# Preparing the projection weights one part per four tiles, and starting the first batch's cache reads one at a time

## The chip, the cores and the metric

The kernel runs on one core of a Trainium2 chip. The metric is the device time of one execution in microseconds (us); a lower time is better. Times of the kernel before: 2635.72, 2637.14 and 2640.85 us, median 2637.14 us.

## The reference

Two layers are computed on x, of 64 sequences by 32 positions by 512 features. What matters here is the first half of the second layer, an attention over new and cached keys:

```python
q = einsum('bsd,ed->bse', x, Wq).reshape(bsz, seqlen, 32, 128)     # Wk, Wv: 8 heads each
q, k = _rope(_rmsnorm(q, q_norm_w), pos), _rope(_rmsnorm(k, k_norm_w), pos)
kc = k_cache[block_table].reshape(bsz, 512, 8, 128)                # 16 pages of 32 keys a sequence
k_all, v_all = concatenate([kc, k]), concatenate([vc, v])
o = softmax(where(valid, q @ k_all * SCALE, -1e30)) @ v_all
x = x + ffn(o @ Wo)
```

Queries, keys and values are float32; each product is split into three products of a high and a low part. Normalization divides each head of 128 by its root mean square, and rotation mixes its two halves with tables of cosines and sines.

## The kernel before, in words

The program runs stages one after another: tables, sessions and layer 0, then `projections`, `attention`, and an output stage. The change lies in `projections` (lines 608 to 876) alone.

The 2048 rows of x are 16 tiles of 128 rows. The 6144 output columns are 12 chunks of 512: chunks 0 to 7 are queries, 8 and 9 keys, 10 and 11 values. `chunk` is the outer loop and the tile the inner one. For a tile, TensorE (PE) multiplies the four pieces of 128 features by a chunk's weights, three matmuls each (`split3`, lines 48 to 50), so 12 matmuls of 512 columns into one of four PSUM buffers `psP`.

For queries and keys a tile then goes through a chain of engines. ScalarE (ACT) squares and sums the four heads and takes the root (`norms`, lines 789 and 793). VectorE (DVE) takes the reciprocal and the three products of the rotation from `psP` (lines 849, 854, 855, 856), which frees `psP`. GpSimd (POOL) adds the products (`straight`, line 714) and multiplies by the reciprocal (`turned`, line 719). TensorE transposes `turned` (line 741) after the matmuls of the tile two further on. ScalarE copies the transposes to one of two `stage` buffers (`copy_out`, line 802), and SyncE's queue (SP) stores that to DRAM (lines 677 and 682). For values, ScalarE copies `psP` to `stage` at once (line 833) and SP stores it (line 686).

A chunk's weights come from DRAM as 1 MB into one of two `wraw` buffers (line 662). ScalarE rounds them to the high part `whi` (line 783), VectorE subtracts to get the low part `wlo` (line 842), in four parts of 128 by 512 each. Before the change, the whole of the next chunk's four parts stands at the head of a chunk's code on both engines:

```python
weights(g + 1, 1 - w, turn0 + w)      # ScalarE, line 807; VectorE likewise, line 860
...
with act.Fori(1 if peel else 0, NT // U) as k:
    for u in range(U):                # U = 4 tiles to a turn
        norms(g * (NT // U) + k, u)
        copy_out(g * (NT // U) + k, u)
```

The weights of chunk 11 are made after the last `copy_out` of the keys, those of chunks 0 and 1 before the first tile.

After the stores of the last key chunk, SP loads 16 page numbers into registers (`sp.load`, line 696), starts 16 reads of 128 KB of the first batch's cached keys into `kst0` (line 699), and only then goes to the stores of the values. After its last `turned`, POOL starts four indirect reads of cached values into `vst0` (line 730), each 128 rows of 4 KB. Each engine runs its own list in order; engines wait for each other by semaphores alone.

Of the kernel before, what the change touches and what calls it, by code (L numbers as in the profile page):

```python
# [8 lines left out]
F32 = mybir.dt.float32  # L9
F32R = mybir.dt.float32r  # L10
I32 = mybir.dt.int32
ALU = mybir.AluOpType
ACT = mybir.ActivationFunctionType
# [3 lines left out]
P = 128  # L17
B, S, D = 64, 32, 512
BT = P // S
NT = B // BT  # L20
DC = D // P
# [4 lines left out]
PAGES, PSIZE, NPP = 64, 32, 16  # L26
L = NPP * PSIZE
# [580 lines left out]
def projections(nc, t, d):  # L608

    NQ, NKC = HQ * HD // D, HK * HD // D  # L610
    NG = NQ + 2 * NKC
    U = 4
    with ExitStack() as ctx:
# [9 lines left out]
        wraw = t["wraw"]  # L623
        whi = [sb(f"whi{i}", [P, DC, D], F32R) for i in range(2)]
        wlo = [sb(f"wlo{i}", [P, DC, D], F32R) for i in range(2)]
# [33 lines left out]
        @block.sync  # L659
        def _(sp):  # L660
            def load(g, w):
                sp.dma_start(wraw[w][:], d["wqkv"][bass.ds(g, 1), :, :, :].rearrange("a p c n -> (a p) c n"))\
                    .then_inc(w_in[w], 16)

            def chunk(g, w, store):

                if not (isinstance(g, int) and g >= NG - 2):
                    sp.wait_ge(wlo_ready, g * DC + DC)
                    load(g + 2, w)
                with sp.Fori(0, NT // 2) as pair:  # L670
                    for u in range(2):
                        sp.wait_ge(stage_ready, g * NT + pair * 2 + u + 1)
                        store(g, pair * 2 + u, u)

            def queries(g, tile, u):
                dst = d["qT"].rearrange("(t j) p (g n) -> t g p j n", j=BT, g=NQ)
                sp.dma_start(dst[bass.ds(tile, 1), bass.ds(g, 1), :, :, :].rearrange("a b p j n -> (a b p) j n"),
                             stage[u][:].rearrange("p j h s -> p j (h s)")).then_inc(stored[u], 16)

            def keys(g, tile, u):  # L680
                dst = d["kTn"].rearrange("(t j) p (g n) -> t g p j n", j=BT, g=NKC)
                sp.dma_start(dst[bass.ds(tile, 1), bass.ds(g - NQ, 1), :, :, :].rearrange("a b p j n -> (a b p) j n"),
                             stage[u][:].rearrange("p j h s -> p j (h s)")).then_inc(stored[u], 16)

            def values(g, tile, u):
                sp.dma_start(d["vn"][bass.ds(tile * P, P), (g - NQ - NKC) * D:(g - NQ - NKC + 1) * D],
                             stage[u][:].rearrange("p j h s -> p (j h s)")).then_inc(stored[u], 16)

            with sp.Fori(0, NQ // 2) as pair:
                for w in range(2):  # L690
                    chunk(pair * 2 + w, w, queries)
            for w in range(2):
                chunk(NQ + w, w, keys)

            pages = [sp.alloc_register(f"page0_{k}") for k in range(NPP)]
            sp.load(pages, d["table"].rearrange("(o n) -> o n", o=1)[:, 0:NPP])
            for k in range(NPP):
                page = sp.snap(pages[k], min_val=0, max_val=PAGES - 1)
                sp.dma_start(t["kst0"][:, k, :, :].rearrange("p h n -> p (h n)"),
                             d["kT"][bass.ds(page, 1), :, :].rearrange("a p n -> (a p) n")).then_inc(t["k_in0"], 16)  # L700
            for w in range(2):
                chunk(NQ + NKC + w, w, values)
            for u in range(2):
                sp.wait_ge(stored[u], 16 * NG * NT // 2)

        @block.gpsimd
        def _(pool):
            nc.gpsimd.memset(eps[:], EPS).then_inc(eps_ready, 1)

            def body(turn, u):  # L710
                n = turn * U + u

                pool.wait_ge(parts_ready, n + 1)
                nc.gpsimd.tensor_tensor(straight[u % 2][:], straight[u % 2][:], crossed[u % 2][:], ALU.add)\  # L714
                    .then_inc(sum_ready, 1)
                if started(turn):
                    pool.wait_ge(heads_mm, n - 3)
                pool.wait_ge(sum_ready, n + 1)
                nc.gpsimd.tensor_tensor(turned[u][:], straight[u % 2][:],
                                        rstd[:, u, :].unsqueeze(2).to_broadcast([P, G4, HD]), ALU.mult)\  # L720
                    .then_inc(turned_ready, 1)

            for u in range(U):
                body(0, u)
            with pool.Fori(1, NN // U) as turn:
                for u in range(U):
                    body(turn, u)

            for c in range(L // P):
                nc.gpsimd.indirect_dma_start(t["vst0"][:, c, :], None, d["v"],  # L730
                                             bass.IndirectOffsetOnAxis(t["vrows"][:, 0, c:c + 1], 0))\
                    .then_inc(t["v_in0"], 16)
# [41 lines left out]

        @block.scalar
        def _(act):
            def weights(g, w, turn):

                act.wait_ge(w_in[w], 16 * (turn + 1))
                if started(turn):  # L780
                    act.wait_ge(proj_mm, (g - 1) * NT)
                for c in range(DC):
                    nc.scalar.activation(whi[w][:, c, :], wraw[w][:, c, :], ACT.Copy).then_inc(whi_ready, 1)

            def norms(turn, u):
                n = turn * U + u
# [17 lines left out]

            def chunk(g, w, turn0, peel):

                weights(g + 1, 1 - w, turn0 + w)
                if peel:
                    for u in range(U):
                        norms(0, u)  # L810
                        if u >= 2:
                            copy_out(0, u)
                with act.Fori(1 if peel else 0, NT // U) as k:
                    for u in range(U):
                        norms(g * (NT // U) + k, u)
                        copy_out(g * (NT // U) + k, u)

            act.wait_ge(eps_ready, 1)
            weights(0, 0, 0)
            chunk(0, 0, 0, True)  # L820
            chunk(1, 1, 0, False)
            with act.Fori(1, (NQ + NKC) // 2) as pair:
# [1 line left out]
                    chunk(pair * 2 + w, w, pair, False)  # L824
            for u in range(2):
                copy_out(NN // U, u)
            weights(NG - 1, 1, NG // 2 - 1)
            with act.Fori(NN // U, NG * NT // U) as turn:
                for u in range(U):
                    n = turn * U + u  # L830
# [5 lines left out]

        @block.vector
        def _(dve):
            def weights(g, w):
                for c in range(DC):  # L840
                    dve.wait_ge(whi_ready, g * DC + c + 1)
                    nc.vector.tensor_tensor(wlo[w][:, c, :], wraw[w][:, c, :], whi[w][:, c, :].bitcast(F32),
                                            ALU.subtract).then_inc(wlo_ready, 1)

            def norms(turn, u, tile, cos, sin):
                n = turn * U + u
                half = HD // 2
                dve.wait_ge(std_ready, n + 1)
                nc.vector.reciprocal(rstd[:, u, :], std[:, u, :]).then_inc(rstd_ready, 1)
                if not is_first(n, 2):  # L850
                    dve.wait_ge(turned_ready, n - 1)
                c = cos[:, bass.ds(tile, 1), :].to_broadcast([P, G4, HD])
                s = sin[:, bass.ds(tile, 1), :].to_broadcast([P, G4, HD])
                nc.vector.tensor_tensor(straight[u % 2][:], psP[u][:], c, ALU.mult)
                nc.vector.tensor_tensor(crossed[u % 2][:, :, 0:half], psP[u][:, :, half:HD], s[:, :, 0:half], ALU.mult)
                nc.vector.tensor_tensor(crossed[u % 2][:, :, half:HD], psP[u][:, :, 0:half], s[:, :, half:HD], ALU.mult)\  # L856
                    .then_inc(parts_ready, 1)

            def chunk(g, w, cos, sin, peel=False):
                weights(g + 1, 1 - w)  # L860
                if peel:
                    for u in range(U):
                        norms(0, u, u, cos, sin)
                with dve.Fori(1 if peel else 0, NT // U) as k:
                    for u in range(U):
                        norms(g * (NT // U) + k, u, k * U + u, cos, sin)

            weights(0, 0)
            chunk(0, 0, t["cosq"], t["sinq"], True)
            chunk(1, 1, t["cosq"], t["sinq"])  # L870
            with dve.Fori(1, NQ // 2) as pair:
                for w in range(2):
                    chunk(pair * 2 + w, w, t["cosq"], t["sinq"])
            for w in range(2):
                chunk(NQ + w, w, t["cosk"], t["sink"])
            weights(NG - 1, 1)


def attention(nc, t, d):
# [911 lines left out]
```

## Time and profile before

| | us |
|---|---|
| median of three timed executions | 2637.14 |
| lowest, highest | 2635.72, 2640.85 |
| the profiled execution's own time | 2629.62 |
| its span, from first to last instruction | 2627.8 |

The profile records one execution: for each instruction its start, duration and engine. PE is TensorE's matmuls, PEld its weight loads, DVE VectorE, ACT ScalarE, POOL GpSimd, SPq SyncE's queue. In the whole span PE is busy 2529.9 us (96%), DVE 1309.8, ACT 1331.6 and POOL 756.3 us. Starts are counted in us from the span's beginning; the projections' matmuls begin at 244.1 and end at about 875.6.

A matmul's recorded duration covers its whole way through the array, while the next one starts earlier; the pace is read from the starts.

### The profile page before, as it was taken

The page shows a single profiled execution, that of the slowest core. Times are in us where ns is not written, and L with a number is a line of the kernel's source. Part 1 is how long each engine was busy: PE and PEld are TensorE (multiplying, and loading weights), DVE is VectorE, ACT ScalarE, POOL GpSimd, SP SyncE. Part 2 cuts the span into 40 slices and gives each one's busy share as a digit, 9 for nine tenths or more (in the row PEclk, how much of TensorE's full clock was granted, in tenths as well). Part 3 has the DMA queues.
Part 4 walks back from the last instruction along what each step waited for, and adds up shares of the span by engine and source line. Part 5 has one row for each costly group of instructions (what it writes and reads, how often), then busy time and mean ns, then how long its engine had stood idle before and what let it go on. Part 6 is the DMA issues. An engine that isn't in the chain of part 4 may idle for free. (4 is left out here: it accounts for less than half of the span.)

```text
span 2627.8 us, 52317 instructions
## 1 busy us (share of the span) xinstructions
PE 2529.9 (96%) x15058; PEld 2141.9 (82%) x15058; DVE 1309.8 (50%) x3681; ACT 1331.6 (51%) x3856; POOL 756.3 (29%) x726
## 2 busy tenths in 40 slices
PE   6999999999998899999999999999999998999998
PEld 4555877778887798999999999999999887888886
DVE  5434555555540355555555555655565556333332
ACT  2223666666651455555565555656566555333331
POOL 5501777767770111121112112211221110101011
PEclk9999999999999999999999999999999999999998
DMA  3211333333333588888888888888888885232330
GB/s 118 83 56 56 96 95 95 112 93 95 96 117 134 182 276 267 271 271 276 270 275 272 279 271 272 270 277 276 274 277 268 280 302 184 89 111 96 103 104 36
DMA packets 366700, 484.73 MB, mean 184 GB/s; under 512 B 35584, under 2 KB 274432, under 8 KB 363952
## 3 DMA queue, kind: packets, MB, share of 16 engines
q1 hardware_dynamic: 310832, 315.66, 38.4%
q0 software_dynamic: 37376, 134.76, 14.7%
q10 hardware_dynamic: 18432, 33.56, 3.4%
q8 instruction: 32, 0.52, 0.1%
q14 instruction: 28, 0.23, 0.0%
HBM read 391.57 MB, written 92.27 MB: 184 GB/s over the span
## 5 line engine op out<-in xcount | busy, mean ns | idle before, releaser
L1067 PE MATMUL psS<-kst,qst 128*128 128x288 f32 (+1 forms) x2048 | 556.9, 395 | 11.6 <-DMA qst<-qT_dram 8.9
L1100 PE MATMUL psO<-pT,vst 128*128 128x128 f32 x4096 | 540.7, 275 | 0.0
L1215 DVE TENSOR_SCALAR p_sb<-p_sb,rtot 128x512 f32<-128x512 f32 x512 | 264.4, 516 | 533.6 <-PE psS L1067 531.3
L1146 ACT ACTIVATE pT<-psTp 128x512 f32<-128x512 f32 x512 | 305.6, 597 | 398.8 <-PE psTp L1085 380.5
L1100 PEld LDWEIGHTS psO<-pT,vst 128*128 128x128 f32 x4096 | 497.5, 192 | 0.0
L1132 ACT ACTIVATE p_sb<-p_sb,negm 128x544 f32<-128x544 f32 x512 | 383.1, 748 | 101.6 <-DVE negm L1202 73.3
L1067 PEld LDWEIGHTS psS<-kst,qst 128*128 128x128 f32 x2048 | 352.1, 192 | 67.5 <-DMA qst<-qT_dram 8.0
L1202 DVE CUSTOM_DVE_ANT_0 p_sb<-psS,mask 128x544 f32<-128x544 f32 x512 | 365.8, 715 | 6.4 <-PE psS L1067 6.4
L48 PE MATMUL psP<-whi,xThi 128*128 128x512 f32 x768 | 316.4, 412 | 12.8 <-ACT stage L833 9.1
L1085 PE MATMUL psTp<-ident,p_sb 128*128 128x128 f32 x2048 | 307.1, 273 | 0.0
L50 PE MATMUL psP<-whi,xTlo 128*128 128x512 f32 x768 | 302.7, 394 | 0.0
L49 PE MATMUL psP<-wlo,xThi 128*128 128x512 f32 x768 | 301.7, 393 | 0.0
L1085 PEld LDWEIGHTS psTp<-ident,p_sb 128*128 128x128 f32 x2048 | 251.9, 141 | 47.9 <-issue 0.2
L1035 POOL DMA_INDIRECT vst<-v_dram,rows x252 | 249.1, 988 | 109.9 <-issue 61.1
L1027 POOL COPY rows<-vrows 128x4 int32 (+1 forms) x63 | 11.7, 186 | 902.9 <-PE psO L1107 902.9
L789 ACT ACTIVATE squares<-psP 128x128 f32<-128x128 f32 x640 | 167.9, 277 | 190.0 <-PE psP L50 190.0
L714 POOL TENSOR_TENSOR straight<-straight,crossed 128x512 f32<-128x512 f32 x160 | 209.2, 1308 | 138.6 <-DVE crossed L856 138.6
L48 PE MATMUL psW<-wohi,oThi 128*128 128x512 f32 x512 | 206.2, 403 | 8.9 <-DVE wolo L1592 8.9
L50 PE MATMUL psW<-wohi,oTlo 128*128 128x512 f32 x512 | 200.9, 392 | 0.0
L49 PE MATMUL psW<-wolo,oThi 128*128 128x512 f32 x512 | 200.7, 392 | 0.0
L1524 ACT ACTIVATE oThi<-raw 128x256 fp32r<-128x256 f32 x256 | 85.5, 405 | 187.5 <-PE psW L50 135.7
L48 PEld LDWEIGHTS psP<-whi,xThi 128*128 128x128 f32 x768 | 145.5, 189 | 39.0 <-ACT stage L833 9.5
(183 smaller groups left out, 3325.4 us busy)
## 6 DMA issues: line engine op xcount, KB each, us to landing
kst<-kT_dram SPq DMA_DIRECT2D x1024, 128.0 KB
qT_dram<-stage SPq DMA_DIRECT2D x128, 256.0 KB, 2.3
qst<-qT_dram SPq DMA_DIRECT2D x64, 512.0 KB
oT_dram<-oT ACTq DMA_DIRECT2D x128, 256.0 KB, 3.2
raw<-oT_dram SPq DMA_DIRECT2D x32, 1024.0 KB, 6.5
wraw<-wqkv_dram SPq DMA_DIRECT2D x12, 1024.0 KB, 5.1
kTn_dram<-stage SPq DMA_DIRECT2D x32, 256.0 KB, 2.3
vn_dram<-stage SPq DMA_DIRECT2D x32, 256.0 KB, 2.0
```

The costliest lines, as they stand in the source:

```text
L48: pe.matmul(out, lhs[0], rhs[0], start=start, stop=False)
L49: pe.matmul(out, lhs[0], rhs[1], start=False, stop=False)
L50: return pe.matmul(out, lhs[1], rhs[0], start=False, stop=stop)
L714: nc.gpsimd.tensor_tensor(straight[u % 2][:], straight[u % 2][:], crossed[u % 2][:], ALU.add)\
L1035: nc.gpsimd.indirect_dma_start(vst[i][:, c, :], None, d["v"], bass.IndirectOffsetOnAxis(rows[i][:, c:c + 1], 0)).then_inc(v_in[i], 16)
L1067: mm = pe.matmul(psS[l % 2][:, cols].rearrange("p (k n) -> p k n", n=PSIZE), qst[i][:, h * ROWS:(h + 1) * ROWS], kst[i][:, some, h, :], st ...
L1085: mm = pe.transpose(psT[l % 2][:, c * P:(c + 1) * P], p_sb[:, l % NH, c * P:(c + 1) * P], t["ident"][:])
L1100: mm = pe.matmul(out[:, l % G4, :], vst[i][:, c, h * HD:(h + 1) * HD], pT[l % 4][:, c * P:(c + 1) * P], start=(l % G4 == 0 and c == 0), st ...
L1132: nc.scalar.activation(p_sb[:, h, :], p_sb[:, h, :], ACT.Exp, bias=negm[:, h:h + 1], scale=-1.0, accum_out=tot[:, h:h + 1]).then_inc(e_rea ...
L1146: nc.scalar.activation(pT[l % 4][:], psT[l % 2][:], ACT.Copy).then_inc(pT_ready, 1)
L1202: nc.vector.tensor_tensor_reduce(out=p_sb[:, h, :], in0=psS[l % 2][:, FIRST:FIRST + W], in1=mask[i][:], scale=-SCALE, scalar=BIG, op0=ALU. ...
L1215: nc.vector.tensor_scalar(p_sb[:, h, 0:L], p_sb[:, h, 0:L], rtot[:, h:h + 1], None, ALU.mult)\
```

## The change

In `projections`, three things change.

1. `weights` on ScalarE and VectorE takes a list of parts. Inside a chunk, one part of the next chunk's weights is made at the head of each turn of four tiles, part k at turn k, addressed by the loop's register. Chunk 0's first turn, which is written out, makes part 0. Chunk 0's own weights and chunk 11's are still made in one go.
2. The second key chunk's code on SP is written out tile by tile. The page registers are loaded before it; after each tile's store, one read of a cached key page is started.
3. POOL's loop over turns ends 8 turns early. The rest is four loops of two turns (8 tiles), each followed by one of the four indirect reads.

```diff
-            for w in range(2):
-                chunk(NQ + w, w, keys)
+            chunk(NQ, 0, keys)
             pages = [sp.alloc_register(f"page0_{k}") for k in range(NPP)]
             sp.load(pages, d["table"].rearrange("(o n) -> o n", o=1)[:, 0:NPP])
-            for k in range(NPP):
+            def first_page(k):
                 page = sp.snap(pages[k], min_val=0, max_val=PAGES - 1)
                 sp.dma_start(t["kst0"][:, k, :, :].rearrange("p h n -> p (h n)"),
...
+            g = NQ + 1
+            sp.wait_ge(wlo_ready, g * DC + DC)
+            load(g + 2, 1)
+            for tile in range(NT):
+                sp.wait_ge(stage_ready, g * NT + tile + 1)
+                keys(g, tile, tile % 2)
+                first_page(tile)
...
-            with pool.Fori(1, NN // U) as turn:
+            CH = L // P
+            GATHER = 2 * CH
+            with pool.Fori(1, NN // U - GATHER) as turn:
                 for u in range(U):
                     body(turn, u)
-            for c in range(L // P):
+            for c in range(CH):
+                with pool.Fori(NN // U - GATHER + 2 * c, NN // U - GATHER + 2 * c + 2) as turn:
+                    for u in range(U):
+                        body(turn, u)
                 nc.gpsimd.indirect_dma_start(t["vst0"][:, c, :], None, d["v"],
...
-            def weights(g, w, turn):
+            def weights(g, w, turn, parts):
                 act.wait_ge(w_in[w], 16 * (turn + 1))
                 if started(turn):
                     act.wait_ge(proj_mm, (g - 1) * NT)
-                for c in range(DC):
-                    nc.scalar.activation(whi[w][:, c, :], wraw[w][:, c, :], ACT.Copy).then_inc(whi_ready, 1)
+                for c in parts:
+                    nc.scalar.activation(whi[w][:, bass.ds(c, 1), :], wraw[w][:, bass.ds(c, 1), :], ACT.Copy)\
+                        .then_inc(whi_ready, 1)
...
-                weights(g + 1, 1 - w, turn0 + w)
                 if peel:
+                    weights(g + 1, 1 - w, turn0 + w, [0])
...
                 with act.Fori(1 if peel else 0, NT // U) as k:
+                    weights(g + 1, 1 - w, turn0 + w, [k])
                     for u in range(U):
```

VectorE's `weights` and `chunk` change in the same way.

## Rows read from the trace of the kernel before

**Rows 1.** Busy time by engine in three stretches, with granted clock (PEclk), DMA share.
```profile
core 0: us, PE busy (x) PEld busy (x) DVE busy (x) ACT busy (x) POOL busy (x), PEclk, DMA share, GB/s
673.00:727.00 54.00, 52.39 (x263) 42.91 (x262) 28.96 (x70) 33.84 (x170) 38.76 (x33) 1.00 0.32 100
...
802.00:808.00 6.00, 5.62 (x14) 4.44 (x15) 0.00 (x0) 2.12 (x4) 0.00 (x0) 0.55 0.44 164
...
815.00:876.00 61.00, 60.74 (x268) 49.94 (x267) 0.00 (x0) 13.40 (x23) 0.00 (x0) 1.00 0.26 99
```

**Rows 2.** PE's waits from 240 to 880: us in total, times, longest.
```profile
PE psTr L741 <- POOL turned L719: 15.8, 10, 1.6
```

**Rows 3.** Timeline of PE inside a chunk (start, us): two transposes five tiles apart.
```profile
696.84 0.60 PE L741 MATMUL psTr<-ident,turned 128*128 128x128 f32 x4
...
712.80 0.60 PE L741 MATMUL psTr<-ident,turned 128*128 128x128 f32 x4
```

**Rows 4.** Timeline of DVE: weight runs at the heads of chunks 1 and 9.
```profile
300.16 4.44 DVE L842 TENSOR_TENSOR wlo<-wraw,whi 128x512 fp32r<-128x512 f32 x4
...
725.49 4.43 DVE L842 TENSOR_TENSOR wlo<-wraw,whi 128x512 fp32r<-128x512 f32 x4
```

**Rows 5.** Timeline of POOL about the head of chunk 8; in brackets its idle time.
```profile
669.41 1.28 POOL L714 TENSOR_TENSOR straight<-straight,crossed 128x512 f32<-128x512 f32 x1 [0.72 <-DVE crossed L856]
670.84 1.04 POOL L719 TENSOR_TENSOR turned<-straight,rstd 128x512 f32<-128x512 f32 x1
672.61 1.68 POOL L714 TENSOR_TENSOR straight<-straight,crossed 128x512 f32<-128x512 f32 x1 [0.73 <-DVE crossed L856]
...
678.29 1.28 POOL L714 TENSOR_TENSOR straight<-straight,crossed 128x512 f32<-128x512 f32 x1 [2.56 <-DVE crossed L856]
```

**Rows 6.** Timeline of PE and its weight loads there.
```profile
672.30 0.58 PEld L741 LDWEIGHTS psTr<-ident,turned 128*128 128x128 f32 x4
...
680.81 0.66 PE L741 MATMUL psTr<-ident,turned 128*128 128x128 f32 x4 [1.61 <-POOL turned L719]
```

**Rows 7.** Timeline of ACT and DVE there.
```profile
669.54 0.28 ACT L789 ACTIVATE squares<-psP 128x128 f32<-128x128 f32 x1 [1.24 <-PE psP L50]
...
671.04 0.18 DVE L849 RECIPROCAL rstd<-std 128x4 f32<-128x4 f32 x1 [1.71 <-ACT std L793]
...
671.42 2.20 ACT L783 ACTIVATE whi<-wraw 128x512 fp32r<-128x512 f32 x4
...
672.44 0.68 DVE L842 TENSOR_TENSOR wlo<-wraw,whi 128x512 fp32r<-128x512 f32 x1
```

**Rows 8.** SP at the end of the keys: register loads (ns min/median/max), page reads.
```profile
L696 SPq TENSOR_LOAD <-table_dram_ptr x1: 2412/2412/2412, 783.8 to 783.8; - x1
L696 SPq TENSOR_LOAD <-table_dram x1: 3350/3350/3350, 786.2 to 786.2; - x1
...
789.79 8.28 SPq L699 DMA_DIRECT2D kst<-kT_dram  x16
```

**Rows 9.** Timeline of ACT and PE in the values: the stall and the restart.
```profile
801.73 1.28 ACT L833 ACTIVATE stage<-psP 128x512 f32<-128x512 f32 x2 [12.89 <-DMA vn_dram<-stage]
...
802.38 0.79 PE L48 MATMUL psP<-whi,xThi 128*128 128x512 f32 x1 [9.05 <-ACT stage L833]
...
807.55 0.39 PE L48 MATMUL psP<-whi,xThi 128*128 128x512 f32 x1
```

**Rows 10.** POOL's indirect reads (ns min/median/max, first and last start).
```profile
L730 POOL DMA_INDIRECT vst<-v_dram,vrows x4: 939/986/1202, 781.3 to 785.4; - x4
```

**Rows 11.** SP's register loads in attention (ns min/median/max).
```profile
L973 SPq TENSOR_LOAD <-table_dram_ptr x63: 836/2150/3819, 880.2 to 2133.4; - x63
...
L973 SPq TENSOR_LOAD <-table_dram x63: 1667/2099/4584, 882.0 to 2135.4; - x63
```

**Rows 12.** DMA issues: count, KB each, median us to landing.
```profile
qT_dram<-stage SPq DMA_DIRECT2D x128, 256.0 KB, 2.3
...
wraw<-wqkv_dram SPq DMA_DIRECT2D x12, 1024.0 KB, 5.1
```

More of the change, by code:

```diff
@@ L818, in _ @@
             act.wait_ge(eps_ready, 1)
-            weights(0, 0, 0)
+            weights(0, 0, 0, range(DC))
             chunk(0, 0, 0, True)
@@ L826, in _ @@
                 copy_out(NN // U, u)
-            weights(NG - 1, 1, NG // 2 - 1)
+            weights(NG - 1, 1, NG // 2 - 1, range(DC))
             with act.Fori(NN // U, NG * NT // U) as turn:
@@ L838, in _, with weights @@
         def _(dve):
-            def weights(g, w):
-                for c in range(DC):
+            def weights(g, w, parts):
+                for c in parts:
                     dve.wait_ge(whi_ready, g * DC + c + 1)
-                    nc.vector.tensor_tensor(wlo[w][:, c, :], wraw[w][:, c, :], whi[w][:, c, :].bitcast(F32),
-                                            ALU.subtract).then_inc(wlo_ready, 1)
+                    nc.vector.tensor_tensor(wlo[w][:, bass.ds(c, 1), :], wraw[w][:, bass.ds(c, 1), :],
+                                            whi[w][:, bass.ds(c, 1), :].bitcast(F32), ALU.subtract).then_inc(wlo_ready, 1)
             def norms(turn, u, tile, cos, sin):
@@ L859, in chunk @@
             def chunk(g, w, cos, sin, peel=False):
-                weights(g + 1, 1 - w)
                 if peel:
+                    weights(g + 1, 1 - w, [0])
                     for u in range(U):
@@ L864, in chunk @@
                 with dve.Fori(1 if peel else 0, NT // U) as k:
+                    weights(g + 1, 1 - w, [k])
                     for u in range(U):
                         norms(g * (NT // U) + k, u, k * U + u, cos, sin)
-            weights(0, 0)
+            weights(0, 0, range(DC))
             chunk(0, 0, t["cosq"], t["sinq"], True)
@@ L875, in _ @@
                 chunk(NQ + w, w, t["cosk"], t["sink"])
-            weights(NG - 1, 1)
+            weights(NG - 1, 1, range(DC))
 def attention(nc, t, d):
```

## The prediction

> **What bounds the kernel now.** I read the busy time by stretch first, then PE's waits, then the timeline about two places where PE waits. In the query and key chunks PE is busy 52.39 of 54 us, POOL 38.76, ACT 33.84 and DVE 28.96 [rows 1]; so PE sets the pace, and only what makes PE wait, or lowers its clock, counts. Inside a chunk five tiles pass in 712.80 - 696.84 = 15.96 us, 3.192 us each [rows 3], 51.07 us for 16. But the heads of chunks 1 and 9 lie (725.49 - 300.16) / 8 = 53.17 us apart per chunk [rows 4]. Each head thus loses 2.09 us, and PE's ten waits for `turned`, 15.8 us in all and at most 1.6 [rows 2], are nine heads and the first tiles' start.
>
> The timeline shows how a head loses them. ACT makes four `whi` parts in 2.20 us from 671.42, DVE four `wlo` parts in a row from 672.44 for 4.4 us [rows 4, 7]. The next tile's rotation stands behind them on DVE, so POOL's `straight` starts at 678.29 after 2.56 us idle instead of 0.72 [rows 5], and PE waits 1.61 us for the `turned` behind it [rows 6].
>
> The second place is in the values. SP loads registers for 2.41 + 3.35 us, then starts 16 page reads in 8.28 us [rows 8], and only then stores values. ACT waits 12.89 us for a store, PE 9.05 us for ACT [rows 9]. PE then restarts at a granted share of 0.55, the 1.2 GHz level, after 9 us without work [rows 1]: its first 12 matmuls take 807.55 - 802.38 = 5.17 us [rows 9], where 12 at full clock take 12 x 61 / 268 = 2.73 us [rows 1], another 2.44 us.
>
> **The change part by part.** Durations are those of the profiled execution, 2629.62 us, span 2627.8. The median shown is 7.5 us above it; I take the difference worked out here from the median.
>
> *Heads of chunks.* Nine heads (chunks 1 to 9) lose 2.09 us each: -18.8 us. Chunk 0 gains nothing: its first tiles wait for the start of the chain, not for parts.
>
> *One part per turn.* 39 parts now stand inside turns (three in chunk 0's loop, four in each of nine chunks). On ACT one takes 2.20 / 4 = 0.55 us, in front of squares that wait 1.24 us for PE anyway [rows 7]: hidden, with 0.69 us left. On DVE one takes 0.68 us where nothing blocks it, in front of a reciprocal before which DVE idles 1.71 us [rows 7]: hidden. What it touches is POOL: `straight` at 672.61, started just behind the first `wlo`, took 1.68 us instead of 1.28 [rows 5]. `turned` comes 0.40 us later, then. It normally ends at 670.84 + 1.04 = 671.88 and PE's weight load for the transpose starts at 672.30 [rows 5, 6]: 0.42 us of slack. So a part costs PE about nothing; I take 0.05 us, 2.0 us in all. Bounds: zero, and the whole 0.68 us paid on POOL, 0.26 x 39 = 10.1 us. Less than zero is excluded, as the removed run is counted above. No row shows the register-addressed form of these instructions; the nearest is DVE's rotation, which already takes its tables by the loop's register, and POOL waits no more than 0.72 us for it [rows 5]. I price the addressing at zero, up to the 0.69 us spare on ACT.
>
> The new chunk's `wlo` is now complete only at turn 3, tile 12, while PE is about one tile ahead; that leaves some three tiles, 9 us, before PE's wait at the next head. SP's wait for `wlo` before a weight load is satisfied too, since SP reaches it after the last store of the preceding chunk.
>
> A rule of the Trainium skill bears on POOL's 0.40 us: "SBUF — State Buffer", section "Who interferes with whom", says that a VectorE instruction with two SBUF inputs and a GpSimd instruction that reads SBUF don't share: whichever is later is blocked until the earlier ends. The 1.68 us row fits it. By that rule it matters who is first; what the other order would give is a rival below.
>
> *Page reads.* They leave the place between keys and values; one goes behind each key store. With them go ACT's and PE's waits and the slow restart: 9.05 + 2.44, so -11.5 us. What could be late next in the values is a store: it lands after 2.3 us [rows 12], and the buffer is wanted two tiles later, 5.5 us; ACT is busy 13.40 of 61 us [rows 1]. A page read costs SP 8.28 / 16 = 0.52 us per tile [rows 8], beside a store of about the same, of 3.19 us in which SP otherwise waits for `stage`: nothing, or 0.5 x 16 = 8 us if that cover went.
>
> *Register loads.* They now stand between the last store of chunk 8 and the 1 MB weight load and first store of chunk 9. Here they took 5.8 us; in attention the sums of the medians, least and greatest are 4.25, 2.5 and 8.4 us [rows 11]. With 4.25 us the weight load starts 4.9 us after the last store, and the next store, 3.2 us after it by rights, goes out behind 1 MB that needs 5.1 us [rows 12]: it lands about 10.9 us after the last store, where ACT wants the buffer at 8.8. ACT is 2.1 us late, less its idle 1.24 and POOL's 0.42: PE loses 0.4 us. With 5.8 us it is 2.0, with 8.4 it is 4.6, with 2.5 nothing. Less than nothing is excluded: nothing waits for the loads. I take 0.5, near the median of the 63 loads.
>
> *Gathers.* Three stand in POOL's turns (the fourth after the last `turned`, as before). They started (785.4 - 781.3) / 3 = 1.37 us apart [rows 10]; POOL idles 0.72 us a tile [rows 5], so the next `straight` is 0.65 us late, 1.05 with the part's 0.40, against 0.42 of slack: 0.6 x 3 = 1.8 us. Bounds: zero, if POOL's idle takes it, and 3 x 1.37 = 4.1. Before, four gathers and 16 pages shared the DMA engines at once; that is part of the stall already counted.
>
> Sum: -18.8 - 11.5 + 2.0 + 1.8 + 0.5 = -26.0 us. From the profiled execution 2603.6, from the median 2611.1.
>
> **The rivals.**
>
> *The other order at the lock.* If the part reaches DVE after POOL has begun `straight`, it waits 1.28 us, then holds up `turned` for its 0.68 us less the 0.15 us gap between the two [rows 5, 7], about 0.5: PE loses 0.1 x 39 = 3.9 instead of 2.0, sum -24.1, 2613. For: ACT may be slower with the register's address. Against: at 672.44 `wlo` was 0.17 us ahead. By the skill's rule above this is what a late part does.
>
> *Each part is paid in full.* POOL loses the whole 0.68 us and PE 0.26 x 39 = 10.1 us: sum -17.9, 2619. For: the slack is only 0.42 us. Against: POOL lost 0.40 in the row.
>
> *The stall moves.* Register loads of 8.4 us cost 4.6 at the head of chunk 9, and half the values' stall stays because the last page and gather still precede the first value stores: -26.0 + 4.1 + 5.8 = -16.1, 2621. For: a weight load and a gather fall in the same microseconds. Against: the 4 MB started at once become 0.6 MB.
>
> *It doesn't do what it says.* The heads' 2.09 us is spread as 0.52 us per part instead of hidden, and half of the values' stall stays: -26.0 + 18.8 - 2.0 + 5.8 = -3.4, 2634. For: DVE and ACT do the same work in all. Against: both idle over 1.2 us in every tile.
>
> *Slower.* Register-addressed parts hold ACT at the head of each turn. The mechanism pays from 0.69 us on ACT plus POOL's 0.42 us; it eats the gain of 28.0 without the parts' own price when it costs PE 28 / 39 = 0.72 us a turn, so from 0.69 + 0.42 + 0.72 = 1.8 us on ACT over the activation itself. At 2.2 us the time is 2637 + 16 = 2653. For: no row shows that form on ACT. Against: the loop's registers are already worked out beside running instructions, and ACT's idle before squares is put down to PE, not to issue [rows 7].
>
> **How the numbers follow.** The forecast's chance is 0.55, its own range -21 to -30 us (the bounds of the small costs on one side, all of them zero on the other), 2607 to 2616. The other order has 0.15, the parts in full 0.12, the moved stall 0.07, no effect 0.06, slower 0.05. Measurements of this kernel tell about 0.2%, 5.3 us, from no change. The first four cases are faster, 0.89; the fifth is the same, 0.06; the last slower, 0.05. The range takes in the first four with some of the timed executions' spread of 5 us: 2605 to 2622.
>
> **What would show it.** Right: heads of chunks 51.1 to 51.3 us apart; `wlo` singly, 0.68 us each; POOL's `straight` 1.68 us once a turn; PE's waits for `turned` under 5 us; no wait of PE in the values, and a granted clock of 1.0 throughout them; projections ending near 849 instead of 875.6. Wrong: PE waiting for `turned` four times a chunk, 0.2 us or more each; ACT waiting for a key store at tile 146; PE's idle in the values of several us; or `squares` starting late because of ACT itself.

## The result, and the profile after

The changed kernel takes 2609.34 us (median of four, 2605.53 to 2612.09) against 2636.52 for the kernel before (median of four): a ratio of 0.9886, 95% interval 0.9874 to 0.9898. The forecast was 2611, range 2605 to 2622. The profiled execution took 2605.53 us; its span is 2603.6 us, 24.2 less than before.

I split both spans at the starts of six matmuls: the first projection, the first and the last transpose of the heads, the last projection, the first and the last scores of the attention. A transpose here is a tile's group of four, counted from its first matmul. Times in us, from the two traces:

| stretch | before | after | change |
|---|---|---|---|
| start to first projection | 244.1 | 244.8 | +0.7 |
| first projection to first transpose | 11.4 | 11.4 | 0.0 |
| first to last transpose (queries, keys) | 526.3 | 511.2 | -15.1 |
| last transpose to last projection (values) | 93.5 | 81.9 | -11.7 |
| to the first scores | 8.0 | 8.2 | +0.3 |
| first to last scores | 1290.4 | 1292.3 | +1.9 |
| to the end | 454.1 | 453.8 | -0.4 |

What the change touches lies in the second, third and fourth line, and it shows in the third and fourth: -26.8 us. The other lines hold unchanged code; how far they vary by themselves is told at the end.

PE's waits from 240 to 855 us: total, times, longest. Of the ten waits for `turned` of [rows 2] one is left, that of the first tiles, and there is none for ACT:

```profile
PE psP L48 <- DVE wlo L857: 3.7, 1, 3.7
PE psTr L754 <- POOL turned L728: 1.3, 1, 1.3
PE psX L509 <- DVE x L602: 1.0, 1, 1.0
```

Busy time by engine from 673 to 727 us, as in the first line of [rows 1], and in the first 54 us of the values. PE is busy almost throughout, and the granted clock in the values is 1.00 where it was 0.55 at the restart:

```profile
core 0: us, PE busy (x) PEld busy (x) DVE busy (x) ACT busy (x) POOL busy (x), PEclk, DMA share, GB/s
673.00:727.00 54.00, 53.89 (x269) 43.97 (x268) 27.48 (x71) 34.31 (x174) 42.23 (x35) 1.00 0.38 117
...
761.00:815.00 54.00, 54.00 (x245) 44.74 (x244) 3.98 (x8) 16.45 (x35) 5.63 (x5) 1.00 0.37 126
```

The timeline about the head of a turn, for ACT, DVE and POOL (start, us). It answers to [rows 5, 7]:

```profile
608.18 0.62 ACT L796 ACTIVATE whi<-wraw  x1
609.54 0.28 ACT L803 ACTIVATE squares<-psP 128x128 f32<-128x128 f32 x1 [0.74 <-PE psP L50]
...
609.23 0.68 DVE L857 TENSOR_TENSOR wlo<-wraw,whi  x1
...
606.18 1.28 POOL L723 TENSOR_TENSOR straight<-straight,crossed 128x512 f32<-128x512 f32 x1 [0.74 <-DVE crossed L871]
...
609.39 1.67 POOL L723 TENSOR_TENSOR straight<-straight,crossed 128x512 f32<-128x512 f32 x1 [0.74 <-DVE crossed L871]
611.21 1.04 POOL L728 TENSOR_TENSOR turned<-straight,rstd 128x512 f32<-128x512 f32 x1
```

One `whi` part now stands in ACT's wait for PE, of which 0.74 us is left. One `wlo` takes 0.68 us. POOL's `straight` behind it takes 1.67 us instead of 1.28, once a turn. And PE's transposes keep their pace across the head of a turn, 3.21 us apart:

```profile
635.05 0.60 PE L754 MATMUL psTr<-ident,turned 128*128 128x128 f32 x4
638.26 0.60 PE L754 MATMUL psTr<-ident,turned 128*128 128x128 f32 x4
641.48 0.60 PE L754 MATMUL psTr<-ident,turned 128*128 128x128 f32 x4
```

In the values ACT still waits for stores at first, but under 1 us each ([rows 9] had 12.89), and from the fifth tile on only for PE:

```profile
772.01 0.60 ACT L848 ACTIVATE stage<-psP 128x512 f32<-128x512 f32 x1 [0.81 <-DMA kTn_dram<-stage]
773.42 0.60 ACT L848 ACTIVATE stage<-psP 128x512 f32<-128x512 f32 x1 [0.81 <-DMA vn_dram<-stage]
774.90 0.60 ACT L848 ACTIVATE stage<-psP 128x512 f32<-128x512 f32 x1 [0.88 <-DMA vn_dram<-stage]
776.33 0.60 ACT L848 ACTIVATE stage<-psP 128x512 f32<-128x512 f32 x1 [0.83 <-PE psP L50]
```

### The profile page after: what moved, and what is told of

Its sections match the earlier page's. It is cut to its first block and busy times, and to the rows that moved or that the text cites. A ratio compares the mean times of both kernels' runs of the same rounds, so it can differ in the third digit from the quotient of the medians.

```text
span 2603.6 us, 52414 instructions
## 1 busy us (share of the span) xinstructions
PE 2527.7 (97%) x15058; PEld 2143.3 (82%) x15058; DVE 1296.2 (50%) x3681; ACT 1332.1 (51%) x3856; POOL 768.0 (29%) x726
## 5 line engine op out<-in xcount | busy, mean ns | idle before, releaser
L1043 POOL COPY rows<-vrows 128x4 int32 (+1 forms) x63 | 11.7, 186 | 901.2 <-PE psO L1123 901.2
L723 POOL TENSOR_TENSOR straight<-straight,crossed 128x512 f32<-128x512 f32 x160 | 220.9, 1381 | 110.0 <-DVE crossed L871 109.9
L728 POOL TENSOR_TENSOR turned<-straight,rstd 128x512 f32<-128x512 f32 x160 | 166.5, 1041 | 22.7
```

## The experiments

Each was timed in turn with the kernel before, whose median was 2641.65 us beside the first four (parts only to parts and pages), 2640.73 beside "loads early, gathers spread" and "three parts a turn", and 2637.20 beside the others; so the ratios compare, not the medians. "Heads" is the stretch from first to last transpose, "values" that from the last transpose to the last projection; both, and PE's waits, are in us and from the profiled execution.

| kernel | median, us | ratio (95%) | heads | values | PE for `turned` | PE in values |
|---|---|---|---|---|---|---|
| before | | 1 | 526.3 | 93.5 | 15.8 | 9.05 |
| after | 2609.34 | 0.9886 (0.9874-0.9898) | 511.2 | 81.9 | 1.3 | 0 |
| parts only | 2624.82 | 0.9937 (0.9921-0.9953) | 508.4 | 93.6 | 1.4 | 8.58 |
| pages only | 2624.78 | 0.9936 (0.9921-0.9952) | 525.9 | 82.3 | 15.7 | 0.18 |
| gathers only | 2637.24 | 0.9985 (0.9973-0.9996) | 526.8 | 90.6 | 15.7 | 5.79 |
| parts and pages | 2608.47 | 0.9884 (0.9865-0.9903) | 508.9 | 81.9 | 1.1 | 0 |
| loads early | 2635.06 | 0.9982 (0.9969-0.9995) | 525.8 | 90.8 | 15.8 | 6.02 |
| loads early, gathers spread | 2630.74 | 0.9956 (0.9939-0.9972) | 526.8 | 86.8 | 15.8 | 3.06 |
| two parts a turn | 2610.98 | 0.9894 (0.9878-0.9910) | 511.4 | 81.8 | 1.5 | 0 |
| part later on DVE | 2610.37 | 0.9897 (0.9882-0.9911) | 511.5 | 81.9 | 2.4 | 0 |
| three parts a turn | 2623.25 | 0.9923 (0.9899-0.9947) | 523.6 | 81.8 | 12.8 | 0 |
| changed again | 2609.02 | 0.9892 (0.9874-0.9910) | 510.8 | 81.9 | 1.3 | 0 |

**Each part of the change alone.** My theory: the heads of the chunks and the stall in the values are two losses, the first due to the run of four parts, the second to the burst of page reads with the register loads ahead of it. The rivals: the heads' loss is only spread over the turns; the gathers, not the pages, make the stall.

Parts only (the change of `weights`, nothing else):

> Only the weight parts are moved into the turns; page reads and gathers stand in one go after the keys as before. If the heads of the chunks and the values' stall are two separate losses: PE's waits for turned shrink from 15.8 us to about 1.3 us (the start alone), the stall of 9 us in the values and its slow restart stay, and the time falls by 14 to 19 us, ratio 0.993 to 0.9947. If the heads' loss is only spread over the turns, PE waits for turned four times a chunk and the time falls by less than 5 us, ratio above 0.998.

The waits at the heads are gone and the stretch is 17.9 us shorter (0.7 of it by a faster mean pace of the other tiles), while the stall stayed at 8.58 us. The rival of a loss that is only spread is out.

Pages only (`first_page` in the second key chunk, register loads ahead of it):

> Only SyncE's part is changed: register loads before the second key chunk, one page read after each of its stores; weights in one run at the heads, four gathers at the end of POOL's list. If the burst of page reads and the register loads ahead of the value stores make the stall: PE's wait in the values falls from 9.05 us to under 1 us, the granted clock stays at 1.0 there, heads stay 53.0 to 53.3 us apart, and the time falls by 10 to 13 us, ratio 0.995 to 0.9962. If the four gathers at once make the stall (2 MB that the stores wait behind), it stays at 5 us or more and the time falls by less than 6 us, ratio above 0.9977.

PE's wait in the values fell to 0.18 us with all four gathers still in one go, and the values are 11.2 us shorter. But ACT still waited up to 4.2 us for a value store, so it was a near thing.

Gathers only (POOL's loop split, nothing else):

> Only POOL's part is changed: one gather per eight tiles among POOL's turns; weights and page reads as before. If the pages make the stall, it stays at 7 to 9 us (the register loads may be a little shorter without 2 MB beside them), the gathers cost PE 0.2 to 0.6 us each, three times, and the time is the same within 3 us, ratio 0.999 to 1.001. If the gathers make the stall, it goes: the time falls by 8 to 12 us, ratio 0.9955 to 0.997.

Neither side was right: PE's wait fell to 5.79 us and the values by 3.0 us. SP's register loads, which stand at the same place as before, tell why. Their times in ns with the gathers spread (to be read beside 2412 and 3350 in [rows 8]):

```profile
L696 SPq TENSOR_LOAD <-table_dram_ptr x1: 1046/1046/1046, 786.0 to 786.0; - x1
L696 SPq TENSOR_LOAD <-table_dram x1: 1767/1767/1767, 787.1 to 787.1; - x1
```

They take 2.8 us instead of 5.8 when 2 MB of gathers are not under way beside them; that is 3.0 of the 3.3 us by which PE's wait fell. In "parts only", where the gathers are in one go as before, they took 5.3. So the stall that I put on the place of the pages was in part the work of the gathers.

Parts and pages (the changed kernel with `for c in range(L // P)` gathers back at the end of POOL's list):

> The changed kernel with the four gathers put back to the end of POOL's list. If the gathers' new place is worth nothing by itself: PE doesn't wait in the values, the three tiles behind a gather no longer take 0.2 us more, and the time is that of the changed kernel or 0.7 us less, a ratio to the kernel before of 0.987 to 0.990. If the gathers' new place is needed, stores of the first value tiles land late behind 2 MB, PE waits 3 us or more in the values and the ratio is above 0.9905.

PE waits for nothing in the values, though ACT waits up to 3.25 us for a store there. With the pages gone, the gathers in one go don't reach PE; and no tile takes 0.2 us more, as those behind a gather do in the changed kernel. The new place of the gathers is worth nothing that can be measured.

**What the values' stall was made of.** In the kernel before, `sp.load` moved to the head of SP's list:

```diff
+            pages = [...]; sp.load(pages, ...)
             with sp.Fori(0, NQ // 2) as pair:
...
-            pages = [...]; sp.load(pages, ...)
             for k in range(NPP):
```

> The kernel before with the two register loads on SyncE moved to the start of the projections; page reads and gathers stay in one go. If SyncE's order sets the stall, the page reads start 6 us earlier and end near 792, the first value store lands 6 us earlier, and PE's wait falls from 9.05 us to about 3, time 5 to 7 us less than before, ratio 0.9974 to 0.998. If the 4 MB of pages and gathers on the shared DMA engines set it (14 us at the 280 GB/s of that stretch), the store still lands near 798 to 800 and PE's wait is 6 us or more, ratio above 0.9985.

PE's wait is 6.02 us, as the second theory of the two had it, and not 3. SP did come to the value stores earlier, but the first of them took longer to land. SP's page reads and value stores, and ACT behind them:

```profile
785.79 8.83 SPq L699 DMA_DIRECT2D kst<-kT_dram  x16
794.95 34.88 SPq L686 DMA_DIRECT2D vn_dram<-stage  x15
...
800.63 1.27 ACT L833 ACTIVATE stage<-psP 128x512 f32<-128x512 f32 x2 [8.48 <-DMA vn_dram<-stage]
```

From the first store's issue to ACT are 800.63 - 794.95 = 5.7 us. In the kernel before they were 801.73 - 798.41 = 3.3:

```profile
798.41 29.52 SPq L686 DMA_DIRECT2D vn_dram<-stage  x14
```

So of the 5.8 us of loads only 3 were gained, and each theory held for a part. With the gathers spread as well:

> The kernel before with two causes of the values' stall taken away and the third left: register loads at the start of the projections, gathers spread over POOL's turns, but the 16 page reads still in one go ahead of the value stores. Loads early alone left PE 6.0 us of wait in the values, gathers spread alone 5.8, of 9.05. If the two gains overlap (the spread gathers help only by making the register loads shorter), the wait stays near 5.5 to 6 us; if they add, it is 2 to 3.5 us and the stretch from the last transpose to the last projection is 87 to 89 us (93.5 before, 81.9 with the pages moved); under 1 us would mean that the burst of pages alone costs nothing.

```profile
788.04 8.31 SPq L699 DMA_DIRECT2D kst<-kT_dram  x16
796.69 31.37 SPq L686 DMA_DIRECT2D vn_dram<-stage  x15
...
800.47 0.50 PE L48 MATMUL psP<-whi,xThi 128*128 128x512 f32 x1 [3.06 <-ACT stage L837]
```

The two gains add: 3.06 us of wait is left, and the values take 86.8 us. So loads early and gathers spread take away 6.7 of the 11.7 us (93.5 - 86.8), and the move of the pages the other 5. The shares depend on the order: with the gathers still in one go, the step from loads early to pages only is worth 8.5 us (90.8 - 82.3), and all the rest, the gathers among it, no more than 0.5. It is the burst and the gathers together that cost most.

In the rows with a wait of 3 us or more the values exceed 81.9 us by more than the wait. The rest is the restart at the lower clock: the tile behind the wait takes 5.17 us in the kernel before and still 4.45 behind a wait of 3.06, where a tile of values takes 2.72.

**How much room a part has.** Two parts at turns 0 and 1 of a chunk, on ACT and DVE:

```diff
-                with act.Fori(1 if peel else 0, NT // U) as k:
-                    weights(g + 1, 1 - w, turn0 + w, [k])
+                with act.Fori(1 if peel else 0, 2) as k:
+                    weights(g + 1, 1 - w, turn0 + w, [k * 2, k * 2 + 1])
...
+                with act.Fori(2, NT // U) as k:
```

> The changed kernel with two weight parts at the heads of turns 0 and 1 of a chunk and none at turns 2 and 3; the same parts in all. If a part is free because POOL's delay of 0.40 us fits its 0.42 us of slack: the second part of a pair is held up by straight, then holds up turned (0.27 us) and the next rotation on VectorE, so PE waits for turned 0.3 to 0.6 us in each of 19 turns, the stretch from the first to the last transpose is 517 to 522 us against 511.2, and the time is 2613 to 2621. If parts are free because both engines idle in sum, two are free as well: no waits of PE, 511 us, 2609.

Nearly free, as the rival had it: the two tiles at a pair are together 0.09 us longer, 1.7 us in 19 turns. The delays that I expected on POOL are there, without their price. POOL, PE and its weight loads (PEld) at one such turn:

```profile
612.18 1.68 POOL L723 TENSOR_TENSOR straight<-straight,crossed 128x512 f32<-128x512 f32 x1 [0.75 <-DVE crossed L875]
614.00 1.30 POOL L728 TENSOR_TENSOR turned<-straight,rstd 128x512 f32<-128x512 f32 x1
...
612.12 0.60 PE L754 MATMUL psTr<-ident,turned 128*128 128x128 f32 x4
615.36 0.66 PE L754 MATMUL psTr<-ident,turned 128*128 128x128 f32 x4
...
611.89 0.59 PEld L754 LDWEIGHTS psTr<-ident,turned 128*128 128x128 f32 x4
...
615.36 0.42 PEld L754 LDWEIGHTS psTr<-ident,turned 128*128 128x128 f32 x4 [0.29 <-POOL turned L728]
```

`straight` and `turned` are 0.40 and 0.26 us longer, and `turned` ends at 615.30; PE's transposes would have begun at 612.12 + 3.21 = 615.33 anyway. So POOL's slack is some 0.65 us, counted to the transposes' matmuls, and not the 0.42 that I counted to their weight load. The weight load does wait for `turned`: it starts 0.06 us behind it. But it usually starts 0.23 us ahead of its matmul (611.89 and 612.12), and this lead can be used up, as here, before PE loses time.

A DVE instruction that delays the part (its result is unused):

```diff
                 with dve.Fori(1 if peel else 0, NT // U) as k:
+                    nc.vector.reciprocal(filler[:], t["cosq"][:, 0:2, :])
                     weights(g + 1, 1 - w, [k])
```

> The changed kernel with a reciprocal of 256 columns of a table into an unused tile put before each part in the turns on VectorE (its result is not used). If the order at the shared port decides: straight now starts first, wlo takes 1.3 to 1.9 us instead of 0.68, straight its usual 1.28, and turned starts 0.4 to 0.6 us late, so PE loses about 0.1 us a turn (39 turns, 4 us): 513 to 517 us from first to last transpose, time 2611 to 2616. If a part only takes its 0.68 us beside POOL, wlo stays 0.68 us and nothing moves: 511 us, 2609.

The filler took 1.74 us, more than I meant, so `wlo` came later still, beside `turned`:

```profile
624.44 1.74 DVE L881 RECIPROCAL filler<-cosq 128x256 f32<-128x256 f32 x1
626.10 0.63 DVE L858 TENSOR_TENSOR wlo<-wraw,whi  x1
...
624.60 1.28 POOL L724 TENSOR_TENSOR straight<-straight,crossed 128x512 f32<-128x512 f32 x1 [0.74 <-DVE crossed L872]
626.03 1.59 POOL L729 TENSOR_TENSOR turned<-straight,rstd 128x512 f32<-128x512 f32 x1
```

Now `turned` loses 0.55 us and `straight` nothing, and the heads' stretch is 511.5: at these tiles PE isn't held up. My 0.1 us a turn was wrong for the same reason, a slack of 0.65. Only behind the three gathers, where POOL is late already, did tiles grow, to 3.55 to 3.61 us from 3.37 to 3.44, and one near the start took 3.70. The order that I meant to test, a part that meets `straight` already running, didn't come about; the price of a late part did.

Three parts at a chunk's first turn, the fourth at its second:

```diff
+                if not peel:
+                    with act.Fori(0, 1) as k:
+                        weights(g + 1, 1 - w, turn0 + w, [0, 1, 2])
...
+                with act.Fori(1, 2) as k:
+                    weights(g + 1, 1 - w, turn0 + w, [3])
...
+                with act.Fori(2, 4) as k:
```

> The changed kernel with three weight parts at the head of a chunk's first turn and the fourth at its second. Two in a turn cost about 0.1 us, four 1.9. If the port's order makes the cost (a second part waits out straight, a third waits out turned, and the next rotation stands behind them all), three end about 0.6 us before four would, and a head costs 1.0 to 1.5 us: 520 to 525 us from first to last transpose against 511, time 2618 to 2623. If only the sum of busy times counts (three parts of 0.68 us against 1.71 us idle on VectorE and POOL's slack), a head costs under 0.4 us: 511 to 515 us.

As parts that wait out POOL's instructions would have it: 523.6 us, 12.3 more than after. Six of nine heads cost 1.2 us at one tile (4.43 us instead of 3.2) and 0.1 at its two neighbours; the other three cost more, of which the last section tells. The three parts take DVE 3.83 us, not 3 x 0.68, and the next rotation is behind them:

```profile
620.36 3.83 DVE L867 TENSOR_TENSOR wlo<-wraw,whi 128x512 fp32r<-128x512 f32 x3
...
625.60 1.28 POOL L723 TENSOR_TENSOR straight<-straight,crossed 128x512 f32<-128x512 f32 x1 [1.95 <-DVE crossed L881]
...
628.12 0.66 PE L754 MATMUL psTr<-ident,turned 128*128 128x128 f32 x4 [1.01 <-POOL turned L728]
```

So one part is free, two cost 0.09 us, three 1.3, four 1.9 (a tile of 5.02 us and its two neighbours of 3.25 in the kernel before). The Trainium skill's "SBUF — State Buffer", section "Who interferes with whom", says that a VectorE instruction with two inputs in SBUF and a GpSimd instruction that reads SBUF exclude each other, and that the order of issue decides which one waits. The rows agree that they exclude each other: 1.68 and 1.59 us where one part meets one POOL instruction, 3.83 us for three parts that alternate with two. Which was first can't be read from the recorded starts: `turned` of 1.59 us starts at 626.03, 0.07 us before the `wlo` beside it.

The changed kernel once more:

> The changed kernel once more, to stand beside the three others. The pace of a tile between two transposes was 3.193 us in 79 and 3.213 us in 52 of the tiles before the change, and 3.213 in nearly all after it. If that pace belongs to the change, nearly all tiles take 3.213 us again; if it varies from execution to execution, the shares differ. Time 2606 to 2612, ratio 0.986 to 0.990.

The pace of 3.213 us came back in most tiles: 118 of 159, against 131 in the first profile; 25 took 3.187. The two kernels with parts in the turns and POOL's loop in one piece had 52 and 63 at 3.213, those with the old weights 26 to 52 with the gathers in one go and 71 and 72 with the gathers spread. So the slow pace goes rather with a split loop on POOL than with the execution, though not always (two parts a turn has 49), and no run isolates what sets it.

## Why the prediction was right

Both mechanisms that the prediction named were there, and their two large terms came out within 1.5 us. The small terms were less well founded. Term by term, -26.0 us was forecast and -26.8 measured in the projections:

- *Heads, -18.8:* -17.3. A head's tiles take 5.02, 3.25 and 3.25 us where three at the mean pace of 3.201 would do: 1.92, nine times. My 53.17 us per chunk was a mean over chunks 2 to 5, in which nearly every tile took 3.213 us, and the others; I set it against the faster pace of 3.192 alone. The mechanism was the one named: parts alone removed the waits, three parts a turn brought most of them back.
- *Parts, +2.0:* nothing. `straight` is 0.39 us longer as forecast, but the slack is 0.65 us: the weight load's lead over its matmul was left out. Even "each part is paid in full" would have cost next to nothing by this: two parts make `turned` 0.66 us late for 0.09.
- *Pages, -11.5:* -11.7, and the stall with its slow restart is gone. Its cause was only half told: with the loads early and the gathers spread, 6.7 us of it are gone though the pages stay where they were. The number came out because the change moves all three. Nor did gathers and pages share the DMA engines for long in the kernel before: the last gather had landed at 790.7, and the page reads were issued from 789.79 on [rows 8]. What the gathers drew out there is the register loads.
- *Register loads, +0.5:* nothing on PE. They took 2.77 us at their new place, not the 4.25 of attention. ACT did wait for a key store at tile 146, 0.91 us. I had listed that among the signs of being wrong, although my own sum has ACT late there; it cost PE nothing. The 10.9 us in that sum is 0.9 more than the 4.9 + 5.1 that it names. The loads and the wait:

```profile
L695 SPq TENSOR_LOAD <-table_dram_ptr x1: 1029/1029/1029, 718.4 to 718.4; - x1
L695 SPq TENSOR_LOAD <-table_dram x1: 1740/1740/1740, 719.5 to 719.5; - x1
...
727.99 0.60 ACT L816 ACTIVATE stage<-psTr 128x512 f32<-128x512 f32 x1 [0.91 <-DMA kTn_dram<-stage]
```

- *Gathers, +1.8:* +0.7. POOL's next `straight` started 1.21 us after `turned` had ended, and at the first of the three gathers the transposes came 3.44 us after the last ones instead of 3.21:

```profile
688.32 1.04 POOL L728 TENSOR_TENSOR turned<-straight,rstd 128x512 f32<-128x512 f32 x1
689.52 1.03 POOL L743 DMA_INDIRECT vst<-v_dram,vrows  x1 [0.15 <-issue]
690.57 1.31 POOL L723 TENSOR_TENSOR straight<-straight,crossed 128x512 f32<-128x512 f32 x1
...
689.68 0.60 PE L754 MATMUL psTr<-ident,turned 128*128 128x128 f32 x4
693.12 0.66 PE L754 MATMUL psTr<-ident,turned 128*128 128x128 f32 x4
```

The delay takes the part as well: in gathers only, where no part delays POOL ahead of the first gather, the transposes behind it came after 3.19 us.

- *Not forecast:* the tiles' pace. Over the 159 intervals the undisturbed tiles' mean rose from 3.2013 to 3.2102 us, +1.4. By it most chunks took 51.4 to 51.6 us from one first `wlo` part to the next, above the 51.1 to 51.3 that I had named as a sign of being right.

The sum of the heads' stretch: -17.3 + 0.7 + 1.4 = -15.2, measured -15.1. What was luck is that four errors, +1.5, -2.0, -0.5 and -1.1, and the pace of +1.4 nearly cancel. The forecast's own range ended at -21 us, and this end doesn't follow from the bounds that I gave: with 10.1, 4.1 and 4.6 us all paid, -30.3 becomes -11.5.

## What to carry to other kernels

Work of a helper engine that fits the idle time once per tile can still stall the engine that bounds the kernel when four pieces of it stand in a row: look at what is queued behind the run, and space it out. Count the slack to the instruction whose delay moves the bound engine's pace: here a weight load that runs ahead of its matmul could be late by its lead for nothing. Test the slack with two and three pieces. A burst on one queue ahead of stores can cost by its place in the queue and by what runs beside it at once; part the two before naming one of them.

## What the runs showed that was not expected

The unchanged rest of the program varies by more than the smaller terms: in the twelve profiles the stretch from first to last scores took 1290.4 to 1299.4 us, and the changed kernel's two profiled spans are 2603.6 and 2611.0 us with heads and values equal within 0.4. A term of under 5 us is better read from its own stretch than from the whole time.

In the kernel with three parts a turn, the heads at tiles 64, 96 and 128, which follow the jump back of the outer loop, cost 1.8 to 2.2 us at one tile instead of 1.2. ACT's first part starts 2.2 us after its last copy there, and the program's instruction DMA queue counts 48 packets where the changed kernel counts 27:

```profile
674.29 1.67 ACT L796 ACTIVATE whi<-wraw 128x512 fp32r<-128x512 f32 x3 [2.19 <-PE psP L50]
...
q14 instruction: 48, 0.39, 0.0%
```

PE, which the row names, had long been done. That the longer loop's code is fetched again there fits both rows, but no run tests it.

What sets a tile's pace at 3.187, 3.193 or 3.213 us stays open too. In the kernel with the part later on DVE it followed the parts through most of the chunks: the one tile in four behind a late `turned` took 3.193 us, the other three 3.213. Why is not shown.
